# Moving the arithmetic of a top-p threshold from ScalarE to GpSimd in a two-step graph kernel

## What was changed

Everything of the threshold's arithmetic except the exponentials and the logarithm is computed by GpSimd: the negated maximum (`top_of`), the level and the density (`guess`), the step from the first sums (`steps`), what the second border needs (`parts`) and that border itself (`border`). ScalarE keeps five functions of one number per row (`lnz`, `rate`, `irho`, `rate1`, `hi`), each with a wait for GpSimd ahead of it but `lnz`. The formulas are written without the offset by `REACH`, so that `move` becomes `fall`, and the reciprocal by logarithm and exponential becomes a power. The passes, the copies and TensorE's program keep their order; ScalarE's first pass over a tile moves from slot 1 to slot 2 and in step 0 the later ones by a slot too, and `hi` of tile b in step 1 from slot 14 to slot 15.

```diff
+            def top_of(T):
+                k = T % 4
+                one = slice(k, k + 1)
+                pool.wait_ge(lg_copied, 2 * T + 2)
+                pl.tensor_scalar(nmax[:, one], mx[:, k, 0:1], mx[:, k, 1:2], -1.0, ALU.max, ALU.mult
+                                 ).then_inc(top_ready, 1)
+                pl.drain()
+                pl.tensor_scalar(shift[:, one], nmax[:, one], -1.0, nmean[:, one], ALU.mult, ALU.add)
+                pl.tensor_scalar(base[:, one], nmax[:, one], nmean[:, one], poly[:, k, 0:1], ALU.subtract, ALU.add)
+                pl.drain()
+
+            def guess(n, T):
                 k = T % 4
                 one, part = slice(k, k + 1), poly[:, k, :]
-                pool.wait_ge(ell_ready, T + 1)
+                pool.wait_ge(lnz_ready, T + 1)
+                pl.tensor_scalar(ell[:, one], lnz[:, one], shift[:, one], None, ALU.add)
+                pl.drain()
                 if n:
-                    pl.tensor_scalar(p_a[:, 0:1], ell[:, one], part[:, 7:8], part[:, 6:7], ALU.mult, ALU.add)
+                    pl.tensor_scalar(p_g[:, 0:1], ell[:, one], part[:, 3:4], part[:, 2:3], ALU.mult, ALU.add)
+                    pl.tensor_scalar(p_g[:, 1:2], ell[:, one], part[:, 7:8], part[:, 6:7], ALU.mult, ALU.add)
                     pl.drain()
-                    pl.tensor_scalar(p_a[:, 1:2], p_a[:, 0:1], ell[:, one], part[:, 5:6], ALU.mult, ALU.add)
+                    pl.tensor_scalar(p_g[:, 2:3], p_g[:, 0:1], ell[:, one], part[:, 1:2], ALU.mult, ALU.add)
+                    pl.tensor_scalar(p_g[:, 3:4], p_g[:, 1:2], ell[:, one], part[:, 5:6], ALU.mult, ALU.add)
                 else:
-                    pl.tensor_scalar(p_a[:, 1:2], ell[:, one], part[:, 6:7], part[:, 5:6], ALU.mult, ALU.add)
-                pl.drain()
-                pl.tensor_scalar(lrho[:, one], p_a[:, 1:2], ell[:, one], part[:, 4:5], ALU.mult, ALU.add
+                    pl.tensor_scalar(p_g[:, 2:3], ell[:, one], part[:, 2:3], part[:, 1:2], ALU.mult, ALU.add)
+                    pl.tensor_scalar(p_g[:, 3:4], ell[:, one], part[:, 6:7], part[:, 5:6], ALU.mult, ALU.add)
+                pl.drain()
+                pl.tensor_scalar(level[:, one], p_g[:, 2:3], ell[:, one], base[:, one], ALU.mult, ALU.add
+                                 ).then_inc(level_ready, 1)
+                pl.tensor_scalar(lrho[:, one], p_g[:, 3:4], ell[:, one], part[:, 4:5], ALU.mult, ALU.add
                                  ).then_inc(lrho_ready, 1)
-
-            def shortfall(n, T):
-                k = T % 4
-                one = slice(k, k + 1)
+                pl.tensor_scalar(tgt[:, one], zrow[:, one], TOP_P, None, ALU.mult)
+                pl.drain()
+                pl.tensor_tensor(rest[:, one], zrow[:, one], tgt[:, one], ALU.subtract)
+
+
+            def aim(n, T):
+                one = slice(T % 4, T % 4 + 1)
                 pool.wait_ge(rate_ready, T + 1)
-                pl.tensor_tensor(p_a[:, 2:3], tgt[:, one], rate[:, one], ALU.mult)
-                pl.tensor_scalar(level_d[:, one], level[:, one], LIFT[n], None, ALU.add)
+                pl.tensor_tensor(p_s[:, T % 2:T % 2 + 1], tgt[:, one], rate[:, one], ALU.mult)
                 if n:
                     pl.tensor_scalar(level_n[:, one], level[:, one], -1.0, None, ALU.mult)
                     pl.tensor_tensor(unrate[:, one], rate[:, one], minus1[:], ALU.pow)
                 pl.drain()
-                pl.tensor_scalar(p_a[:, 3:4], p_a[:, 2:3], -(N / 2 + (0.0 if n else AIM[0])), None, ALU.add)
-                pl.drain()
-                pool.wait_ge(pc_done, 2 * T + 1)
-                pl.tensor_tensor(short[:, one], p_a[:, 3:4], sums[:, k, 0:1], ALU.subtract).then_inc(short_ready, 1)
-
-            def second_parts(T):
+                pl.tensor_scalar(short[:, one], p_s[:, T % 2:T % 2 + 1], -(N / 2 + (0.0 if n else AIM[0])), None, ALU.add)
+                pl.drain()
+
+            def shortfall(T):
                 k = T % 4
                 one = slice(k, k + 1)
+                pool.wait_ge(pc_done, 2 * T + 1)
+                pl.tensor_tensor(short[:, one], short[:, one], sums[:, k, 0:1], ALU.subtract)
+                pl.drain()
+
+            def steps(n, T):
+                k = T % 4
+                one = slice(k, k + 1)
+                pool.wait_ge(irho_ready, T + 1)
+                pool.wait_ge(pc_done, 2 * T + 2)
+                pl.tensor_scalar(lack[:, one], sums[:, k, 1:2], -0.5, short[:, one], ALU.mult, ALU.add)
+                if n == 0:
+                    pl.tensor_scalar(p_m[:, 0:1], sums[:, k, 1:2], -BUMP, BUMP * (2 * FEW + 1.0 - N), ALU.mult, ALU.add)
+                pl.drain()
+                pl.tensor_scalar(step[:, one], lack[:, one], irho[:, one], -REACH, ALU.mult, ALU.max)
+                if n == 0:
+                    pl.tensor_scalar(lift[:, one], p_m[:, 0:1], 0.0, level[:, one], ALU.max, ALU.add)
+                pl.drain()
+                sign = 1.0 if n else -1.0
+                pl.tensor_scalar(slope[:, one], step[:, one], sign * BEND[n], sign, ALU.mult, ALU.add
+                                 ).then_inc(step_ready, 1)
+                pl.drain()
+
+            def parts(T):
+                k = T % 4
+                one = slice(k, k + 1)
+                pl.tensor_tensor(fall[:, one], step[:, one], slope[:, one], ALU.mult)
+                pl.tensor_scalar(half_n[:, one], sums[:, k, 1:2], 0.5, None, ALU.mult)
+                pl.drain()
+                pl.tensor_scalar(p_m[:, 1:2], fall[:, one], 0.0, 2.0, ALU.is_le, ALU.mult)
+                pl.tensor_tensor(level1[:, one], level[:, one], fall[:, one], ALU.subtract)
+                pl.drain()
+                pl.tensor_scalar(sign_m[:, one], p_m[:, 1:2], -1.0, None, ALU.add)
+                pl.drain()
+                pl.tensor_tensor(p_m[:, 2:3], fall[:, one], sign_m[:, one], ALU.mult)
+                pl.drain()
+                pl.tensor_scalar(p_m[:, 3:4], irho[:, one], PRIOR, p_m[:, 2:3], ALU.mult, ALU.subtract)
+                pl.drain()
+                pl.tensor_scalar(p_m[:, 4:5], p_m[:, 3:4], 0.5, None, ALU.mult)
                 pool.wait_ge(rate1_ready, T - NT + 1)
-                pl.tensor_tensor(p_b[:, 0:1], rate1[:, one], unrate[:, one], ALU.mult)
-                pl.tensor_scalar(p_b[:, 1:2], move[:, one], 0.0, 2.0, ALU.is_ge, ALU.mult)
-                pl.tensor_scalar(level1_d[:, one], level_d[:, one], move[:, one], None, ALU.add)
-                pl.tensor_scalar(half_n[:, one], sums[:, k, 1:2], 0.5, None, ALU.mult)
-                pl.drain()
-                pl.tensor_scalar(sign_m[:, one], p_b[:, 1:2], -1.0, None, ALU.add)
-                pl.tensor_scalar(p_b[:, 4:5], p_b[:, 0:1], 0.5, 0.5, ALU.mult, ALU.add)
-                pl.tensor_tensor(p_b[:, 2:3], lack[:, one], p_b[:, 0:1], ALU.mult)
-                pl.drain()
-                pl.tensor_tensor(p_b[:, 3:4], move[:, one], sign_m[:, one], ALU.mult)
-                pl.tensor_scalar(p_b[:, 2:3], p_b[:, 2:3], -AIM[1], None, ALU.add)
-                pl.drain()
-                pl.tensor_scalar(p_b[:, 3:4], irho[:, one], PRIOR, p_b[:, 3:4], ALU.mult, ALU.add)
-                pl.drain()
-                pl.tensor_tensor(mid_w[:, one], p_b[:, 4:5], p_b[:, 3:4], ALU.mult)
-                pl.tensor_tensor(lack_w[:, one], p_b[:, 2:3], p_b[:, 3:4], ALU.mult).then_inc(parts_ready, 1)
+                pl.tensor_tensor(p_m[:, 5:6], rate1[:, one], unrate[:, one], ALU.mult)
+                pl.drain()
+                pl.tensor_scalar(mid_w[:, one], p_m[:, 5:6], 1.0, p_m[:, 4:5], ALU.add, ALU.mult)
+                pl.tensor_tensor(p_m[:, 0:1], lack[:, one], p_m[:, 5:6], ALU.mult)
+                pl.drain()
+                pl.tensor_scalar(lack_w[:, one], p_m[:, 0:1], -AIM[1], p_m[:, 3:4], ALU.add, ALU.mult)
+                pl.drain()
+
+            def border(T):
+                k = T % 4
+                one = slice(k, k + 1)
+                pool.wait_ge(pc2_done, T - NT + 1)
+                pl.tensor_scalar(p_c[:, 0:1], sums2[:, one], -0.5, half_n[:, one], ALU.mult, ALU.add)
+                pl.tensor_scalar(p_c[:, 1:2], sums2[:, one], -BUMP, BUMP * (2 * FEW + 1.0 - N), ALU.mult, ALU.add)
+                pl.drain()
+                pl.tensor_scalar(p_c[:, 2:3], p_c[:, 0:1], sign_m[:, one], PRIOR, ALU.mult, ALU.add)
+                pl.tensor_scalar(p_c[:, 3:4], p_c[:, 0:1], mid_w[:, one], lack_w[:, one], ALU.mult, ALU.add)
+                pl.tensor_scalar(lift[:, one], p_c[:, 1:2], 0.0, level1[:, one], ALU.max, ALU.add)
+                pl.drain()
+                pl.tensor_tensor(p_c[:, 4:5], p_c[:, 2:3], minus1[:], ALU.pow)
+                pl.drain()
+                pl.tensor_scalar(step[:, one], p_c[:, 3:4], p_c[:, 4:5], -REACH, ALU.mult, ALU.max)
+                pl.drain()
+                pl.tensor_scalar(slope[:, one], step[:, one], -BEND[1], -1.0, ALU.mult, ALU.add).then_inc(border_ready, 1)
+                pl.drain()
 
...
             for n in range(STEPS):
```

(227 more changed lines are left out.)

12 lines of the change are left out of this document (1 added, 11 removed).

## The program it belongs to

```python
h = relu(layernorm(x)) ; X = h ; Xf = Xa = X          # x (4096, 128), adj (4096, 4096)
R = (adj + I) / rowsum(adj + I)
for n in range(2):
    q, k = Xa @ W1.T @ W2.T, Xa @ W3.T
    p = softmax(q @ k.T, axis=-1)
    # top-p: of every row keep the largest probabilities until their running sum passes 0.9
    A = p * keep ; A = A / rowsum(A)
    Xf, Xa = R @ Xf, A @ Xa
    Z = Z + Xf @ U1[n].T + Xa @ U2[n].T
x = x + layernorm(X + Z) * ln_g + ln_b
Wh = relu(layernorm(x)) @ W
e = leaky_relu(Wh @ a[:128] + (Wh @ a[128:]).T, 0.2)   # (4096, 4096)
out = x + softmax(where(adj > 0 or diagonal, e, -9e15), axis=1) @ Wh
```

## The kernel as it stood

| | us |
|---|---|
| time, median of 3 runs (2562.99 to 2568.91) | 2568.04 |
| the profiled execution, and its span | 2563.01, 2561.2 |
| busy over the span: PE, DVE, ACT, POOL | 2036.5, 2010.9, 1852.7, 763.8 |
| 128 to 1000 us, most of step 0: PE, DVE, ACT, POOL; clock 0.96 | 780.47, 696.10, 653.51, 266.02 |
| 1130 to 1900 us, most of step 1: the same; clock 0.89 | 595.26, 646.55, 635.18, 313.73 |
| step 1, in that window: DVE idle ahead of `under`, until ACT's `hi` | 34.2 |
| step 1, in that window: DVE idle ahead of the copies of logits, until PE | 29.7 |

### Profiler output for the unedited kernel

The page is one execution under the profiler, slowest core; times in us unless marked ns, Lnnn a source line. Parts: engine busy times, 40 slices in busy tenths (PEclk is TensorE's granted clock), DMA queues, the critical chain, the costliest instruction groups (busy, mean ns, idle before and its releaser), DMA issues.

```text
span 2561.2 us, 44067 instructions
## 1 busy us (share of the span) xinstructions
PE 2036.5 (80%) x15407; PEld 1782.0 (70%) x15407; DVE 2010.9 (79%) x3784; ACT 1852.7 (72%) x2917; POOL 763.8 (30%) x1525
## 2 busy tenths in 40 slices
PE   3659999999998996188877787788488792899998
PEld 1338788788877894067767676677377791888888
DVE  3499888888888831678788878888988824999996
ACT  3588788877888733999988789789399621666665
POOL 0135232433234201333433542544244301111110
PEclk9679999999999997589989899899799895999999
DMA  2102222222222332012332234233233336455451
GB/s 57 40 20 91 91 90 95 93 91 90 90 95 75 99 116 80 2 53 69 65 78 74 73 79 79 73 77 77 38 77 75 96 95 201 173 192 193 175 195 59
DMA packets 73983, 235.88 MB, mean 92 GB/s; under 512 B 11376, under 2 KB 52208, under 8 KB 53232
## 3 DMA queue, kind: packets, MB, share of 16 engines
q1 hardware_dynamic: 72560, 231.61, 30.3%
q10 hardware_dynamic: 1152, 1.05, 0.2%
HBM read 220.30 MB, written 12.34 MB: 91 GB/s over the span
## 4 chain that ended last, share of the span: by engine, by line
PE 43%; ACT 20%; DVE 13%; issue 10%; DMA 5%; DVEq 4%; ACTq 4%; SPq 0%; POOL 0%; POOLq 0%
PE ps_lg L1461 5%; PE ps_tp L1507 5%; PE ps_a L1532 5%; ACT unread L752 4%; PE ps_a L1517 4%; PE ps_r L1658 4%; PE ps_r L1517 4%; PE ps_r L1532 4%; PE ps_a L1658 4%; ACT e_ring L719 4%; DMA adj_ring<-in_adjt 3%; PE ps_lg L1647 3%; DVE cand L1137 2%; ACT at_ring L824 2%; DVE e_ring L1055 2%
## 5 line engine op out<-in xcount | busy, mean ns | idle before, releaser
L824 ACT COPY at_ring<-ps_tp 128x512 f32<-128x512 f32 x512 | 288.2, 578 | 285.1 <-PE ps_tp L1507 280.6
L1461 PE MATMUL ps_lg<-k_t,q_cur 64*128 64x512 f32 x1024 | 291.4, 692 | 188.2 <-DVE e_ring L1055 174.9
L752 ACT ACTIVATE unread<-e_ring,minus,rate 128x4096 uint8<-128x4096 f32 x108 | 410.6, 3802 | 5.0 <-issue 0.6
L1507 PE MATMUL ps_tp<-ident,e_ring 128*128 128x128 f32 x1728 | 279.3, 287 | 115.4 <-ACT at_ring L824 115.4
L1055 DVE TENSOR_SCALAR_CACHE_REDUCE e_ring<-ps_lg 128x2048 f32<-128x2048 f32 x108 | 247.5, 2291 | 154.1 <-PE ps_lg L1461 148.9
L1137 DVE MAX8 cand<-w_buf 128x8 f32<-128x256 f32 x1024 | 340.1, 410 | 0.1
L1507 PEld LDWEIGHTS ps_tp<-ident,e_ring 128*128 128x128 f32 x1728 | 206.5, 147 | 184.2 <-ACT at_ring L824 138.5
L541 POOL TENSOR_SCALAR tgt<-zrow 128x1 f32<-128x1 f32 x64 | 126.3, 1974 | 608.9 <-ACT e_ring L719 486.0
L1461 PEld LDWEIGHTS ps_lg<-k_t,q_cur 64*128 64x128 f32 x1024 | 98.3, 206 | 293.5 <-DVE e_ring L1055 178.9
L1130 DVE SCALAR_TENSOR_TENSOR w_buf<-e_ring,hi 128x4096 f32<-128x4096 f32 x54 | 242.1, 4483 | 72.2 <-ACT hi L815 63.9
L1256 DVE SCALAR_TENSOR_TENSOR e_ring<-e_ring,vst 128x4096 f32<-128x4096 f32 x49 | 217.9, 4482 | 22.4 <-issue 22.4
(11 more groups left out here) (360 smaller groups left out, 4816.9 us busy)
## 6 DMA issues: line engine op xcount, KB each, us to landing
adj_ring<-in_adjt SPq DMA_DIRECT2D x128, 1024.0 KB, 5.1
e_ring<-in_adj SPq DMA_DIRECT2D x16, 2048.0 KB, 7.6
adj_ring<-in_adj SPq DMA_DIRECT2D x16, 2048.0 KB, 7.6
q_cur<-q_scratch SPq DMA_DIRECT2D x64, 64.0 KB, 2.3
z_scratch<-z_out SPq DMA_DIRECT2D x16, 128.0 KB, 1.7
k_t<-z_scratch SPq DMA_DIRECT2D x16, 128.0 KB, 2.1
k_t<-in_x SPq DMA_DIRECT2D x16, 128.0 KB, 2.2
x_scratch<-k_t SPq DMA_DIRECT2D x16, 128.0 KB, 5.3
```

Source lines behind the costliest of these rows:

```text
L752: sc.activation(unread[:], exps_of(T), (ACT.Relu, ACT.Sign)[kind], bias=minus1[:], scale=rate[:, k:k + 1], accum_out=sums[:, k, kind:kind ...
L824: sc.copy(at_ring[:, i % 4, :], ps_tp[:, use % 2, :]).then_inc(tp_out, 1)
L1461: mm = t_.matmul(ps_lg[:, u, 512 * c:512 * c + 512], q_cur[rows, g % 2, P * j:P * j + P], k_t[rows, col:col + 512], start=True, stop=True)
L1507: mm = t_.transpose(bank[:, P * i:P * i + P], exps_of(T)[:, P * blk:P * blk + P], ident[:])
```

## Timing with the edit

The kernel now needs 0.99% more time.

The kernel after takes 2593.93 us (2590.59 to 2596.06), the kernel before beside it 2567.09 us: a ratio of 1.0099 with a 95% interval of 1.0086 to 1.0112. The change costs 1%, about 27 us. The profiled execution of the kernel after has a span of 2594.3 us against 2561.2 us.

A forecast was written before the change was run, and what follows sets the result against it. No engine was taken to bound the two steps alone. From 2568 us, some 50 us lost in step 0 and 80 us gained in step 1 gave 2538 us, range 2480 to 2605 us.

The forecast's parts named there:

- ScalarE loses about 8 us of arithmetic a pair in step 0 and 14.6 in step 1: ScalarE, both steps: about 5 us a tile removed in step 0 and 8.7 in step 1, some 1.2 left.
- a GpSimd instruction beside the keeps lasts until they let go: GpSimd beside VectorE's two keeps of 8.88 us: a 0.2 us instruction took 4.21 us; only one slips in between.
- the guess of tile b in step 0 ends about 1 us behind them: Step 0, GpSimd: at least three dependent instructions end behind the keeps; the pass starts near 616 in place of 612.5.
- a loop in step 0 of 55.5 us a pair: Step 0: logits, candidates, keep, guess, pass, copies, logits; 55.5 us against 51.8, 15 pairs, a loss of some 50 us.
- The sum: Whole kernel: 2568 us plus 50 lost in step 0 less 80 gained in step 1, giving 2538 us.
- a gain of 80 us: Step 1, VectorE: most waits for `hi` and logits, some 80 us in all 16 pairs, should go.
- The way to the other side: Step 1: guess of b, queued behind a's parts, caught by keeps; 3 us a pair, gain only 20, total 2598 us.

## Afterwards

### Why the prediction was wrong

The main cause: in step 1, GpSimd cannot run beside VectorE's two keeps of a pair (the zeroing of what top-p drops, 8.88 us together), and the change had put onto GpSimd, in one queue, the parts of tile a and the guess of tile b, which fall due just then. With keeps of the same length that do not stop GpSimd, in step 1 alone (a match-and-replace that leaves out the zeroing), the changed kernel took 2529.3 us in place of 2593.9, and the unchanged kernel with the same keeps 2566.5 us in place of 2567.5. So without these stops the change would have been a gain of 1.5%; with them it is a loss of 1%.

- Forecast: ScalarE loses about 8 us of arithmetic a pair in step 0 and 14.6 in step 1 (the forecast's own terms, 8.7 less 1.2 us for each of two tiles, give 15.0). It came: ScalarE's busy time fell by 289 us, or 18 us for a pair of both steps, and the forecast had counted the gaps between the small instructions too.
- Forecast: a GpSimd instruction beside the keeps lasts until they let go, one slipping in between the two, and the guess of tile b in step 0 ends about 1 us behind them. It came so: the rate starts 1.2 us behind the keeps in every pair from 2 to 13.
- Forecast: this closes a loop in step 0 of 55.5 us a pair, a loss of some 50 us. This step failed. The pairs took 51.1 us against 52.4 before, and step 0 as a whole came out 3 us shorter, since its first three pairs lost 12 us. The sum had left the first pass of b in its old slot, although the change moves it behind one more copy. With the old slots of all passes and borders of step 0 put back, the pairs took 57.9 us, step 0 took 1020.3 us in place of 930.7, and the kernel took 2690.2 us: the loop exists, and the new slots are what opened it. That it is the slot of b's first pass was read in the trace, where ScalarE makes one copy more while it would have stood 4.6 us for the level; it was not tried alone.
- Forecast: in step 1 most of VectorE's waits for `hi` and for logits go, a gain of 80 us. This step failed, and by its sign: step 1 took 35 us more. The relief was counted as if it lay on the path. What lay on it was the end of the keeps, the guess behind them, the pass, the next copy and TensorE's chunks up to the logits. The rate of b came 4.3 us behind the keeps in place of 1.4. From pair 0 to pair 15 VectorE waited 49.2 us for `hi` where it had waited 41.5, and 51.0 us for logits where it had waited 34.4.
- The stops are not the whole of this miss. With the keeps that do not stop GpSimd the waits for `hi` did go, down to 9.9 us, but those for logits stayed at 39.2, and step 1 was 27 us shorter than before, a third of the 80. That ScalarE's relief would also take away the waits for TensorE is what no run showed.
- The way to the other side, named with 2598 us, is what happened in step 1: the guess of b queued behind the parts of a and caught by the keeps, at 3 us in a pair like the one numbered 10 (65.2 us against 62.2) and 2.3 us in the mean of 15. Its total was close by luck, since it kept the 50 us lost in step 0 and a gain of 20 us in step 1, where the runs showed a gain of 3 and a loss of 35. Two errors of opposite sign met.
- The guess is not the whole of the loss. With the guess of b ahead of the parts of a the kernel took 2588.6 us, as the border was late instead (`hi` waited 3.4 us for GpSimd). With the level's part of the guess back on ScalarE step 1 regained 17 of its 35 us, and step 0 lost more than that, for 2601.2 us.

What stays open: why the first three pairs of step 0 take 12 us more. They do so (157 to 160 us against 144.7) in every kernel that has the arithmetic on GpSimd, whatever its slots or keeps, but no run isolated it. In step 1 the change left the first pass of b in its slot; whether a later one would open the loop there, as in step 0, was not tried. VectorE's `under` also stops GpSimd; that it holds back the second step of tile b by 4.2 us in the changed kernel (a GpSimd instruction at 1682.80) was read in the trace, and what it costs was not tried.

### What to carry to other kernels

Before small arithmetic goes from ScalarE to GpSimd, list the VectorE instructions with two SBUF inputs and place each GpSimd chain against them: here a chain of instructions of 0.2 to 0.6 us with two 4.5 us instructions in its way ended 13.2 us behind the start of the first, in place of 4.6 us, and moving it about in the queue helped 5 us of 65. Relief for an engine is worth what its last wait on the loop allows, so follow one period around (who ends last, then who) before counting busy time saved. And a latency is hidden by work that can be done meanwhile: the later slots of step 0, with one copy more ahead of the wait, were worth some 89 us here, which a diff shows only as a slot number.

### What the runs showed of the hardware

- Where VectorE's two keeps run back to back, a GpSimd instruction gets done at the seam between them, and the next one is caught by the second keep. In the pair at 1729 us one GpSimd instruction ended with the first keep, and the next was stopped until the end of the second, 4.35 us.
- Whether a VectorE instruction stops GpSimd does not go by its length or size. Of 223 GpSimd instructions that started beside the 4.41 us match-and-replace in place of the keep, none took over 1 us (0.28 in the mean); 52 of 53 beside the 4.48 us keep did (3.83). Both read and write 128x4096 floats in place.
